# Another order for the prologue of a two-layer grouped-convolution kernel

**Profile.** The page is one execution under the profiler, slowest core; times in us unless marked ns, Lnnn a source line. Parts: engine busy times, 40 slices in busy tenths (PEclk is TensorE's granted clock), DMA queues, the critical chain, the costliest instruction groups (busy, mean ns, idle before and its releaser), DMA issues.

```text
span 2087.1 us, 73606 instructions
## 1 busy us (share of the span) xinstructions
PE 1990.0 (95%) x29730; PEld 1450.1 (69%) x29730; DVE 1974.7 (95%) x2135; ACT 1703.2 (82%) x2307; POOL 554.5 (27%) x1033
## 2 busy tenths in 40 slices
PE   3899999999999999999999999999999999999986
PEld 2567777777677777777777777777777777777765
DVE  4999999999999999999999999999999999999983
ACT  1778888888888888888888888888888888888864
POOL 1222222222222232232222222222222322222221
PEclk7999999999999999999999999999999999999997
DMA  5589999999999999999999999999999999999945
GB/s 129 134 241 261 259 260 263 264 256 259 261 259 260 259 262 262 260 257 262 259 262 258 262 259 262 259 263 256 260 261 260 261 262 260 261 262 257 258 158 161
DMA packets 243579, 518.19 MB, mean 248 GB/s; under 512 B 25984, under 2 KB 26240, under 8 KB 243328
## 3 DMA queue, kind: packets, MB, share of 16 engines
q1 hardware_dynamic: 210560, 411.39, 68.7%
q0 software_dynamic: 32768, 102.83, 18.6%
HBM read 205.84 MB, written 205.52 MB: 197 GB/s over the span
## 4 chain that ended last, share of the span: by engine, by line
PE 77%; issue 8%; ACT 7%; DVE 4%; DMA 3%; POOL 0%; ACTq 0%; SPq 0%; DVEq 0%
PE ps L323 17%; PE ps L301 16%; PE ps L355 11%; PE ps L315 11%; PE ps L345 9%; ACT out_sb L453 7%; PE ps L291 7%; PE ps L338 5%; DVE acc_sb L615 3%; DMA q_sb<-acc_sb 2%; PE ps L319 2%; POOL q_sb L242 0%; DMA x_sb<-x 0%; ACT h_sb L422 0%; PE ps L278 0%
## 5 line engine op out<-in xcount | busy, mean ns | idle before, releaser
L615 DVE SCALAR_TENSOR_TENSOR acc_sb<-h_sb,taps_sb,acc_sb 128x784 f32<-128x784 f32 x2048 | 1950.0, 1031 | 66.8 <-ACT h_sb L422 60.7
L242 POOL DMA_DIRECT2D q_sb<-acc_sb x1024 | 547.5, 537 | 1511.7 <-DVE acc_sb L615 1486.6
L453 ACT ACTIVATE out_sb<-ps 112x1024 f32<-112x1024 f32 (+1 forms) x512 | 441.4, 914 | 210.4 <-PE ps L355 210.4
L442 ACT ACTIVATE mid_sb<-ps 128x896 f32<-128x896 f32 (+1 forms) x512 | 394.7, 822 | 99.0 <-PE ps L323 99.0
L323 PEld LDWEIGHTS ps<-ident_sb,x_sb 112*128 112x128 f32 x3584 | 351.6, 143 | 105.5 <-issue 105.5
L291 PE MATMUL ps<-ident_sb,x_sb 112*128 112x112 f32 x3584 | 395.7, 262 | 11.3 <-DMA x_sb<-x 9.1
L323 PE MATMUL ps<-ident_sb,x_sb 112*128 112x112 f32 x3584 | 405.7, 265 | 0.0
L412 ACT COPY xt_sb<-ps 128x896 f32<-128x896 f32 (+1 forms) x512 | 392.7, 829 | 11.3 <-PE ps L291 10.9
L291 PEld LDWEIGHTS ps<-ident_sb,x_sb 112*128 112x128 f32 x3584 | 353.6, 142 | 23.5 <-issue 13.6
L422 ACT ACTIVATE h_sb<-ps,shift_c 128x448 f32<-128x448 f32 (+1 forms) x512 | 274.0, 591 | 35.7 <-PE ps L301 34.3
L315 PE MATMUL ps<-q_sb,w_sb 32*128 32x448 f32 (+1 forms) x2048 | 242.5, 541 | 42.8 <-ACT out_sb L453 20.9
(11 more groups left out here) (62 smaller groups left out, 220.1 us busy)
## 6 DMA issues: line engine op xcount, KB each, us to landing
x_sb<-x SPq DMA_DIRECT2D x128, 896.0 KB, 6.3
out<-out_sb SPq DMA_DIRECT2D x128, 896.0 KB, 4.9
q_sb<-acc_sb POOLq DMA_DIRECT2D x1024, 98.0 KB, 4.0
x_sb<-x SPq DMA_DIRECT2D x128, 672.0 KB, 7.3
out<-out_sb SPq DMA_DIRECT2D x128, 672.0 KB, 4.9
out_sb<-w SPq DMA_DIRECT2D x1, 128.0 KB, 6.3
ident_sb<-ident SPq DMA_DIRECT2D x1, 64.0 KB, 2.2
out_sb<-w SPq DMA_DIRECT2D x4, 16.0 KB, 5.2
```

The source lines that it names most:

```text
L242: nc.gpsimd.dma_start(q_sb[n][QUAD * r:QUAD * (r + 1), slot, :], src).then_inc(q_moved[n][slot], 16)
L442: nc.scalar.activation(mid_sb[:, uw, 2 * pair:2 * pair + 2, a:b], ps[:, 2 * pair:2 * pair + 2, 0:b - a], ACT.Relu).then_inc(mid_ready, 1)
L453: nc.scalar.activation(dst.rearrange("p t (r c) -> p r t c", c=P), src, ACT.Relu).then_inc(o_ready, 1)
L615: nc.vector.scalar_tensor_tensor(out=total, in0=window, scalar=taps_sb[:, n, k:k + 1], in1=total, op0=ALU.mult, op1=ALU.add).then_inc(taps ...
```

**Timings so far.**

| what | value |
|---|---|
| time, median of 3 runs | 2087.86 us (2086.93 to 2088.15) |
| the profiled execution: its own time / its span | 2088.89 us / 2087.1 us |
| TensorE matmul busy | 1990.0 us, 95% of the span |
| VectorE busy | 1974.7 us, 95% |
| ScalarE busy | 1703.2 us, 82% |
| GpSimd busy | 554.5 us, 27% |
| the chain that ended last, by engine | PE 77%, issue 8%, ACT 7%, DVE 4%, DMA 3% |
| mean granted TensorE clock | 0.982 |

**Computes.**

```python
# x: (32, 56, 56, 512) float32; two layers, each with its own parameters
h = group_conv1x1(x, w1, b1)              # 8 groups, 512 -> 128 channels
h = relu(bn(h, bn1))
h = channel_shuffle(h, 8)
h = bn(depthwise3x3(h, dw_w, dw_b), bn2)  # SAME padding
h = bn(h, bn3)
h = bn(group_conv1x1(h, w2, b2), bn4)     # 8 groups, 128 -> 512 channels
x = relu(x + h)
# bn(x) = gamma * (x - mean) * rsqrt(var + 0.001) + beta
```

**Change tried.** The parameter columns are turned on TensorE before the first transposes, and the root is taken by ScalarE ahead of its first step. The weights of conv1 are loaded before those of the second convolution, and scaled first; conv1 of unit 0 waits for them alone (`w1_ready`). The output scales are spread after conv1 of unit 0, the bias after the transposes of unit 1. ScalarE copies the spread bias to SBUF, and GpSimd makes the high and low parts, layer 0 before its first move and layer 1 after it. `bias_wide` is gone: the matmul of `out_part` reads `bias_rows` with a step of zero. Of the padded buffers `h_sb` only the borders are cleared.

```diff
             load(0, 0, 0)
-            sp.dma_start(w2_in, w2).then_inc(w2_loaded, 16)
-            sp.dma_start(masks_in, masks[:, 0:GROUPS // HALVES]).then_inc(w2_loaded, 16)
             sp.wait_ge(blocks, 1)
...
             load(0, 0, 1)
+            sp.dma_start(w2_in, w2).then_inc(w2_loaded, 16)
+            sp.dma_start(masks_in, masks[:, 0:GROUPS // HALVES]).then_inc(w2_loaded, 16)
...
             for n in range(LAYERS):
-                nc.gpsimd.memset(h_sb[n][:, :, :], 0.0).then_inc(borders, 1)
+                nc.gpsimd.memset(h_sb[n][:, 0:PH:PH - 1, :], 0.0)
+                nc.gpsimd.memset(h_sb[n][:, 1:PH - 1, 0:PW:PW - 1], 0.0).then_inc(borders, 1)
...
+            def bias(l):
+                pool.wait_ge(bias_copied, l + 1)
+                whole, low = (b[:, C * l:C * (l + 1)] for b in (bias_all, bias_low))
+                high = bias_rows[:, l, :]
+                then(nc.gpsimd.tensor_copy(high, whole))
+                then(nc.gpsimd.tensor_tensor(low, whole, high.bitcast(F32), ALU.subtract))
+                then(nc.gpsimd.tensor_scalar(low, low, row_is[:, 1:2], None, ALU.mult))
+                then(nc.gpsimd.tensor_scalar(whole, high.bitcast(F32), row_is[:, 0:1], None, ALU.mult))
+                nc.gpsimd.tensor_tensor(high, whole, low, ALU.add).then_inc(bias_ready, 1)
...
+            bias(0)
             for s in range(LAG_DW0, TOTAL + LAG_DW1):
                 if active(s, LAG_DW0):
                     move(0, s - LAG_DW0, mid_filled)
+                if s == LAG_DW0:
+                    bias(1)
                 if active(s, LAG_DW1):
                     move(1, s - LAG_DW1, o_filled)
...
-            def prepare():
+            def turn_columns():
                 pe.wait_ge(perms_ready, 1)
                 pe.matmul(ps[:, 0, 0:COLS], hidden_perm, cols_sb[:, PLAIN, :], start=True, stop=True)
                 pe.matmul(ps[:, 1, 0:COLS], tiled_perm, cols_sb[:, PLAIN, :], start=True, stop=True)\
                   .then_inc(cols_turned, 1)
+            def spread_hidden():
+                pe.wait_ge(blocks, 2)
+                pe.wait_ge(hidden_diags_ready, 1)
+                pe.matmul(ps[:, 0, 0:LAYERS * P], ones_sb, diag_1, start=True, stop=True).then_inc(hidden_scales_spread, 1)
                 pe.wait_ge(w2_loaded, 16 * 2)
                 pe.matmul(ps[:, 2, 0:LAYERS * HALVES * PER], tiled_perm, w2_in, start=True, stop=True)
                 pe.matmul(ps[:, 3, 0:GROUPS // HALVES], tiled_perm, masks_in, start=True, stop=True)\
                   .then_inc(w2_turned, 1)
-
-                pe.wait_ge(blocks, 2)
+            def spread_output():
                 pe.wait_ge(diags_ready, 1)
                 for l in range(LAYERS):
-                    pe.matmul(ps[:, l, :], ones_sb, diag_4[:, C * l:C * (l + 1)], start=True, stop=True)
-                pe.matmul(ps[:, 2, 0:LAYERS * P], ones_sb, diag_1, start=True, stop=True).then_inc(scales_spread, 1)
-
+                    mm = pe.matmul(ps[:, l, :], ones_sb, diag_4[:, C * l:C * (l + 1)], start=True, stop=True)
+                mm.then_inc(scales_spread, 1)
+            def spread_bias():
                 pe.wait_ge(weights_scaled, 1)
...
+                if z == 0 and part == 0:
+                    pe.wait_ge(bias_ready, LAYERS)
...
-                    pe.matmul(ps[0:TILE, r, 0:P * n], ones_rows[rows, 0:TILE],
-                              bias_wide[rows, 0:n, :].rearrange("p t c -> p (t c)"),
+                    pe.matmul(ps[0:TILE, r, 0:P * n].rearrange("p (t c) -> p t c", c=P), ones_rows[rows, 0:TILE],
+                              bias_rows[rows, 1, P * r:P * (r + 1)].unsqueeze(1).broadcast_to((QUAD, n, P)),
...
+                    if w == 0:
+                        pe.wait_ge(bias_ready, 1)
...
-                    if isinstance(s, int) and s == 0:
-                        prepare()
-                        pe.wait_ge(bias_ready, 1)
+                    if s == 0:
+                        spread_hidden()
+                        pe.wait_ge(w1_ready, 1)
+                    if s == 1:
+                        spread_bias()
                     conv1(0, 0, xt_sb, (xt_ready, 4 * s + 3), None)
                     conv1(0, 1, xt_sb, (xt_ready, 4 * s + 4), None)
+                    if s == 0:
+                        spread_output()
             pe.wait_ge(params_loaded, 16 * 2)
+            turn_columns()
...
-                        act.wait_ge(prep, 2)
-                        nc.scalar.activation(root_c, inv_c, ACT.Sqrt).then_inc(roots, 1)
-                        act.wait_ge(bias_ready, 1)
+                        act.wait_ge(w1_ready, 1)
                         act.wait_ge(borders, LAYERS)
+                    if isinstance(s, int) and s == 1:
+                        act.wait_ge(bias_spread, 1)
+                        for l in range(LAYERS):
+                            nc.scalar.copy(bias_all[:, C * l:C * (l + 1)], ps[:, l, :]).then_inc(bias_copied, 1)
                     for part in range(2):
                         h_part(0, s, u, part, active(s, UNITS))
                     tap0(0, s, u, halved(s, u, i, 0) if active(s, 2) else None)
+            act.wait_ge(prep, 2)
+            nc.scalar.activation(root_c, inv_c, ACT.Sqrt).then_inc(roots, 1)
             run_steps(act, step, 0, IMAGES, TOTAL - 1 + LAG_OUT)
...
-                nc.vector.tensor_scalar(diag_1[:, P * l:P * (l + 1)], ident_sb[:, :],
-                                        scale_c[:, HIDDEN, BN * l:BN * l + 1], None, ALU.mult)
-                for c in range(CHUNKS):
-                    last = nc.vector.tensor_scalar(diag_4[:, C * l + P * c:C * l + P * (c + 1)], ident_sb[:, :],
-                                                   scale_c[:, PLAIN, BN * l + 3 + c:BN * l + 4 + c], None, ALU.mult)
+                last = nc.vector.tensor_scalar(diag_1[:, P * l:P * (l + 1)], ident_sb[:, :],
+                                               scale_c[:, HIDDEN, BN * l:BN * l + 1], None, ALU.mult)
+            last.then_inc(hidden_diags_ready, 1)
...
+            dve.wait_ge(w1_loaded, 16 * 2 * LAYERS)
+            dve.wait_ge(hidden_scales_spread, 1)
+            for l in range(LAYERS):
+                for a in range(2):
+                    last = nc.vector.tensor_tensor(
+                        w1_sb[:, l, :, :].rearrange("p c (t b k a) -> p a (c t) b k", t=2, b=4, k=2)[:, a],
+                        w1_in[:, HID * l:HID * (l + 1)].rearrange("p (g a b k) -> p a g b k", g=GROUPS, a=2, b=4)[:, a],
+                        ps[:, 0, P * l:P * (l + 1)].rearrange("p (g b k a) -> p a g b k", g=GROUPS, b=4, k=2)[:, a],
+                        ALU.mult)
+            last.then_inc(w1_ready, 1)
+            for l in range(LAYERS):
+                for c in range(CHUNKS):
+                    last = nc.vector.tensor_scalar(diag_4[:, C * l + P * c:C * l + P * (c + 1)], ident_sb[:, :],
+                                                   scale_c[:, PLAIN, BN * l + 3 + c:BN * l + 4 + c], None, ALU.mult)
+            last.then_inc(diags_ready, 1)
...
             then(last)
-            nc.vector.memset(tmp_c, 0.0).then_inc(diags_ready, 1)
-
-            dve.wait_ge(w1_loaded, 16 * 2 * LAYERS)
             dve.wait_ge(scales_spread, 1)
             for r in range(CHUNKS):
                 rows = slice(QUAD * r, QUAD * (r + 1))
-                nc.vector.tensor_tensor(w2_sb[rows, :, :], w2_sb[rows, :, :], ps[rows, 0:LAYERS, P * r:P * (r + 1)],
+                last = nc.vector.tensor_tensor(w2_sb[rows, :, :], w2_sb[rows, :, :], ps[rows, 0:LAYERS, P * r:P * (r + 1)],
                                         ALU.mult)
-            for l in range(LAYERS):
-                for a in range(2):
-                    last = nc.vector.tensor_tensor(
-                        w1_sb[:, l, :, :].rearrange("p c (t b k a) -> p a (c t) b k", t=2, b=4, k=2)[:, a],
-                        w1_in[:, HID * l:HID * (l + 1)].rearrange("p (g a b k) -> p a g b k", g=GROUPS, a=2, b=4)[:, a],
-                        ps[:, 2, P * l:P * (l + 1)].rearrange("p (g b k a) -> p a g b k", g=GROUPS, b=4, k=2)[:, a],
-                        ALU.mult)
-            then(last)
-            nc.vector.memset(tmp_c, 0.0).then_inc(weights_scaled, 1)
+            last.then_inc(weights_scaled, 1)
...
-            dve.wait_ge(bias_spread, 1)
-            for l in range(LAYERS):
-                then(nc.vector.tensor_copy(bias_rows[:, l, :], ps[:, l, :]))
-                low = bias_low[:, C * l:C * (l + 1)]
-                then(nc.vector.tensor_tensor(low, ps[:, l, :], bias_rows[:, l, :].bitcast(F32), ALU.subtract))
-                then(nc.vector.tensor_scalar(low, low, row_is[:, 1:2], None, ALU.mult))
-                then(nc.vector.scalar_tensor_tensor(out=bias_rows[:, l, :], in0=bias_rows[:, l, :].bitcast(F32),
-                                                    scalar=row_is[:, 0:1], in1=low, op0=ALU.mult, op1=ALU.add))
-            for r in range(CHUNKS):
-                rows = slice(QUAD * r, QUAD * (r + 1))
```

(21 more changed lines are left out.)

**After the run.** Run time went down by 0.77%.

The kernel after takes 2071.28 us (median of 4 runs, 2067.03 to 2072.2), the kernel before 2087.39 us (median of 4 runs, 2083.05 to 2088.15): ratio 0.9923, 95% interval 0.9904 to 0.9942, so 16 us less. The profiled execution took 2071.09 us, its span is 2069.3 us.

What follows compares the result with a forecast made beforehand. The prediction took the first tap's start as deciding, the fill then paced by VectorE and later TensorE's steady order. Gains 16.5 + 5.5 minus 2 given back make 20 us, so 2068 us, range 2061 to 2077.

Steps and rivals of the forecast that it cites:

- The direction: Whole kernel: the time after the change would be lower than before, chance 0.93 faster, 0.03 the same, 0.04 slower.
- The first tap: Prologue: VectorE's first tap, at 51.73 us before, would start earlier by two terms, 16.5 us and 5.5 us.
- VectorE goes to its taps straight from the bias diagonals: Prologue: nothing left between bias diagonals and first tap, where 16.6 us lay before; gain about 16.5 us.
- the diagonals end near 29.5 us: Prologue: bias diagonals, ending at 35.13 us before, would end near 29.5 us; gain another 5.5 us.
- start at 16 to 17 us: Prologue: conv1 of the first unit would start at 16 to 17 us instead of 47.26.
- Given back: Before the first moves: GpSimd's ten bias operations may hold VectorE up, taken as a loss of 2 us.
- VectorE pace the fill from the first tap on: Fill: VectorE, running 21 taps without a break, sets the pace, and later the steady order of TensorE.
- the split taken off VectorE's way: Prologue: splitting the bias into rows becomes GpSimd's work, counted within the gain of about 16.5 us.
- The clearing: Prologue: clearing only borders removes most of the 5.86 us memset, so the column turn can start near 5 us.
- The step of zero: Wide bias matmuls: reading with step zero should leave the steady state as it was.
- The danger named: Wide bias matmuls a third longer from the step-zero read: 119.4 us grow by 40, time about 2108; slower overall 0.04.

**Why the forecast held, and which of its terms were wrong.**

The forecast was 2068 us, 20 us under the kernel before; measured were 2071.28 us, 16 us under. The direction held, and so did the main mechanism, that VectorE's first depthwise tap starts earlier because the prologue's steps stand in another order. That the size came out near is in part luck: the first tap came almost 6 us earlier than forecast, and almost 6 us more than forecast were given back behind it.

**Main cause: the order.** With the clearing of borders alone and the step of zero put into the kernel before, it took 2084.97 us, 2.45 us under the kernel before. With the new order as well, but the split of the bias into high and low part still on VectorE, it took 2070.59 us, as good as the whole change. So about 14 us of the 16 are the order of the prologue. Putting only the turn of the parameter columns back behind the first unit's transposes cost 7.9 us of that (2079.18 us). The rest is, by the timeline, conv1, its eviction and tap 0, which stood between the bias and the first tap before (47.26 to 51.73 us) and now run beside the spreads, and faster matmuls; no run tried that part alone.

**The first tap: forecast 22 us earlier, measured 27.8 us (51.73 to 23.97).** The step "VectorE goes to its taps straight from the bias diagonals" held: they end at 24.05 us, and the tap is the next thing. The step "the diagonals end near 29.5 us" was mis-sized by 5.5 us. Some 2 us of this lie ahead of conv1, which the forecast had start at 16 to 17 us and which started at 14.46. Another 3 us are matmul durations taken from stretches of the kernel before in which TensorE waited much and the granted clock was 0.50: in the new order conv1 took 1.52 instead of 2.84 us and the spread of the output scales 1.98 instead of 3.75. TensorE is busy there for 9.4 of the 10 us, and the clock is granted in full. The rows give a stretch, the busy time and count of PE, PEld, DVE, ACT and POOL, then the granted clock and DMA share, first from the kernel before, then from the kernel after:

```profile
20.00:30.00 10.00, 4.60 (x6) 1.83 (x6) 4.88 (x22) 0.00 (x0) 0.00 (x0) 0.50 0.92 230
```

```profile
10.00:20.00 10.00, 9.40 (x64) 6.70 (x63) 6.06 (x26) 6.43 (x9) 0.00 (x0) 1.00 1.07 285
```

**Given back: forecast 2 us, measured 7.7 us.** The lead of 27.8 us at the first tap is 20.1 us at the eleventh move (a move is four DMAs of GpSimd that regroup a finished unit). The forecast had VectorE pace the fill from the first tap on, and GpSimd's ten bias operations hold it up a little. What held was GpSimd itself: the operations take 1.7 to 2.4 us each, save the two copies, and stand five before the first move and five before the second. From 26.78 us to the second move at 48.39 the chain of waits is GpSimd's alone; that unit's taps had ended at 44.85. The lead is 24.5 us at the first move (60.56 to 36.07 us) and 20.6 us at the second (69.00 to 48.39 us), and about that much stays. The second move of the kernel before:

```profile
69.00 2.14 POOL L242 DMA_DIRECT2D q_sb<-acc_sb  x4 [6.18 <-DVE acc_sb L615]
```

With one copy per layer left on GpSimd, and the other eight operations left out, the lead stayed at 28.4 us and the time fell to 2059.91 us, so GpSimd it was, and not the loads of x. Moving the split from VectorE to GpSimd therefore bought 27.8 - 19.4 = 8.4 us at the first tap and lost nearly all of it again: the term that the forecast counted as gain, the split taken off VectorE's way, is worth about nothing in the time (2070.59 us with the split on VectorE).

The taps beside GpSimd's operations slowed too: 21 took 27.45 us instead of 22.20. The durations of one tap (min/median/max ns) in the first 21, before and after:

```profile
L615 DVE SCALAR_TENSOR_TENSOR acc_sb<-h_sb,taps_sb,acc_sb x21: 1028/1035/1035, 51.7 to 72.9; 128x784 f32<-128x784 f32 x21
```

```profile
L652 DVE SCALAR_TENSOR_TENSOR acc_sb<-h_sb,taps_sb,acc_sb x21: 1023/1260/1935, 24.0 to 50.4; 128x784 f32<-128x784 f32 x21
```

A tap reads two SBUF tensors, and beside GpSimd's work it took up to 0.9 us longer. The Trainium skill's page "SBUF — State Buffer", section "SBUF: two separate sides", says that VectorE with two SBUF inputs and a GpSimd operation that reads SBUF exclude each other on a shared pair of ports, and that the later one waits for the whole of the other. The trace agrees in kind, but not in that: the tap from 32.71 to 34.05 us took 1.34 us and ended inside the GpSimd operation that is recorded from 31.75 to 34.10 us. No run separates the ports from another cause of the slower taps.

**The clearing: right that it frees the turn, wrong that it counts.** The forecast took the clearing of borders alone as part of the head start. With the whole buffers cleared again the turn came at 7.64 instead of 3.94 us, yet the first tap only 0.4 us later and the time 0.75 us higher: the load and the transposes of the first unit, from 8.19 to 13.23 us, set the start of conv1.

**The step of zero: no change, as forecast.** The 1024 wide bias matmuls have the same least, median and longest duration (420, 477 and 764 ns) with and without it. The danger named, a read a third longer, did not appear.

**The last 4 us.** Of the 20.1 us at the eleventh move 17.8 us are left over the two profiled spans and 16 us over the medians. Of this, 1.3 us go by a move near the end (2011.01 and 1992.17 us, lead 18.8 us) and one more behind it; where the rest went no run settles, and single executions scatter by that much. The other kernels show such a gap as well: 18.6 us at the eleventh move and 16.8 us in the time with the split on VectorE, 10.9 and 6.9 us with the columns turned late, 28.4 and 27.5 us with only a copy on GpSimd.

**What to carry to other kernels.**

In a prologue of small dependent pieces, look for what has its inputs early and stands behind something unrelated: here the column turn, whose inputs were ready by 7.51 us at the latest and which was issued at 14.65 us. When work is taken off a busy engine, ask what the new engine does next: five operations ahead of each of the first two moves cost as much as they freed (2071.28 us with the split on GpSimd, 2070.59 us on VectorE). When matmul durations are taken from a stretch at half the granted clock, count with both levels: the bias spread, 3.78 us in the kernel before, took 1.98 us in the profiled run of the kernel after and up to 3.78 us in those of its variants.

**What was not expected of the hardware.**

- GpSimd needed 2.17 us for a 128x512 float32 multiplication by a column, VectorE 0.49 us for the same (40.46 us in the kernel before); a subtraction took 1.70 us, or 1.09 us where VectorE stood still for part of it, against 0.69 us on VectorE with one input in PSUM. GpSimd's operations ran mostly beside VectorE's taps; no run has them alone. The Trainium skill's page "GPSIMD Engine Reference", section "4.1 Engine selection", puts two-input operations at about half of VectorE's speed and one-input ones near line rate: the first agrees roughly, the multiplication here was over four times slower.
- The same bias spread took 1.98 us in the profiled run of the kernel after and 3.78 us in that with the full clearing, by the granted clock: 1.00 from 20 to 30 us in the one, 0.66 in the other. It took 3.78 us also in the run where GpSimd makes layer 1's bias parts later, whose instructions are the same up to the first move. So the same instructions can have either from one execution to the next; GpSimd's work began 2.2 to 2.4 us later in these two, and no trace shows why.
- A GpSimd memset held VectorE's copies up: with the full clearing, two pairs of copies that take 0.3 us each with the borders alone took 1.23 and 3.94 us, and the last ended at 7.50 us, with the memset (7.45 us).
